# A recurrent scan on five engines: the first sweep written out instead of looped

### What is the reference?

```python
def _L0_ffn_ref(x, W, V, gamma, beta):
    Wx = jnp.einsum('bti,hi->bth', x, W)
    flat = Wx.reshape(B * T, H)
    Wx = ((flat - mean) * jax.lax.rsqrt(var + BN_EPS) * gamma + beta).reshape(B, T, H)
    def step(yt, wx_t):
        yt = jax.nn.sigmoid(wx_t + yt @ V.T)
        return (yt, yt)
    _, ys = jax.lax.scan(step, zeros, jnp.swapaxes(Wx, 0, 1))
    return jnp.swapaxes(ys, 0, 1)

x = x + _L0_conv_ref(_ln_c(x), ...)
t = _to_tokens(x)
t = t + _L0_ffn_ref(_ln_t(t), ...)
x = _from_tokens(t, x)
```

### What does the change do?

For the first sweep (v is a Python 0) every engine's rounds become a Python loop, so the instructions are written out and their waits compare with constants; a repeated sweep (v is a register) still runs the loop. The condition for TensorE's chunk start becomes r == 0, so that it holds in the first round alone as before.

```diff
@@ -3262,8 +3262,13 @@
             return bank[:, 0:GI * K].rearrange("p (b k) -> p b k", k=K)
 
         def rounds(eng, v, do_round):
-            with eng.Fori(0, ROUNDS) as r:
-                do_round(v, r)
+
+            if isinstance(v, int):
+                for r in range(ROUNDS):
+                    do_round(v, r)
+            else:
+                with eng.Fori(0, ROUNDS) as r:
+                    do_round(v, r)
 
         def if_again(eng, sweep, after=None):
 
@@ -3334,8 +3339,12 @@
                 load_t(r + 1, RING - 1)
 
             def sweep(v):
-                with sp.Fori(0, ROUNDS - 2) as r:
-                    round_and_loads(v, r, RING)
+                if isinstance(v, int):
+                    for r in range(ROUNDS - 2):
+                        round_and_loads(v, r, RING)
+                else:
+                    with sp.Fori(0, ROUNDS - 2) as r:
+                        round_and_loads(v, r, RING)
                 round_and_loads(v, ROUNDS - 2, KEPT_FROM)
                 for u in range(RING - 1):
                     store(v, ROUNDS - 1, u)
@@ -3388,8 +3397,12 @@
                     last.then_inc(added, 1)
 
             def sweep(v):
-                with pool.Fori(0, ROUNDS - 1) as r:
-                    do_round(v, r)
+                if isinstance(v, int):
+                    for r in range(ROUNDS - 1):
+                        do_round(v, r)
+                else:
+                    with pool.Fori(0, ROUNDS - 1) as r:
+                        do_round(v, r)
                 do_round(v, ROUNDS - 1)
 
 
@@ -3456,9 +3469,14 @@
                 window(wx_w[u], steps_before(v, r, u))
 
             def wx_rounds(v):
-                with dve.Fori(0, ROUNDS - 1) as r:
-                    for u in range(RING):
-                        do_window(v, r, u)
+                if isinstance(v, int):
+                    for r in range(ROUNDS - 1):
+                        for u in range(RING):
+                            do_window(v, r, u)
+                else:
+                    with dve.Fori(0, ROUNDS - 1) as r:
+                        for u in range(RING):
+                            do_window(v, r, u)
                 for u in range(KEPT_FROM):
                     do_window(v, ROUNDS - 1, u)
                 for n in range(WARM):
@@ -3515,12 +3533,16 @@
 
             def do_round(v, r):
                 for u in range(RING):
-                    window(u % 2, steps_before(v, r, u), 0, isinstance(r, int) and u == 0)
+                    window(u % 2, steps_before(v, r, u), 0, isinstance(r, int) and r == 0 and u == 0)
 
             def sweep(v):
                 do_round(v, 0)
-                with pe.Fori(1, ROUNDS) as r:
-                    do_round(v, r)
+                if isinstance(v, int):
+                    for r in range(1, ROUNDS):
+                        do_round(v, r)
+                else:
+                    with pe.Fori(1, ROUNDS) as r:
+                        do_round(v, r)
 
             sweep(0)
 
```

### Where does the old version spend its time?

The page is one execution under the profiler, slowest core; times in us unless marked ns, Lnnn a source line. Parts: engine busy times, 40 slices in busy tenths (PEclk is TensorE's granted clock), DMA queues, the critical chain, the costliest instruction groups (busy, mean ns, idle before and its releaser), DMA issues.

```text
span 1753.2 us, 31772 instructions
## 1 busy us (share of the span) xinstructions
PE 1612.4 (92%) x8880; PEld 952.9 (54%) x8880; DVE 1416.5 (81%) x4029; ACT 1256.1 (72%) x2826; POOL 1320.5 (75%) x914
## 2 busy tenths in 40 slices
PE   1389999999999999999999999999999999798895
PEld 0134555555555555555555555554555555687774
DVE  8789987888788878887888788888787666797785
ACT  5476887777777777777777777777776555697785
POOL 5659988888888888888888888877788612076656
PEclk9999999999999999999999999999999999898997
DMA  4012343232323222222223222232222136879998
GB/s 156 1 62 83 97 131 99 97 97 88 103 95 102 87 98 97 98 96 97 97 97 98 97 97 97 97 108 85 97 73 85 61 105 244 341 288 407 414 391 333
DMA packets 95566, 240.78 MB, mean 137 GB/s; under 512 B 5776, under 2 KB 72464, under 8 KB 88848
## 3 DMA queue, kind: packets, MB, share of 16 engines
q1 hardware_dynamic: 95376, 238.57, 37.8%
HBM read 137.63 MB, written 100.66 MB: 136 GB/s over the span
## 4 chain that ended last, share of the span: by engine, by line
PE 83%; issue 6%; DVE 5%; ACT 3%; POOL 2%; DMA 0%; DVEq 0%; ACTq 0%; SPq 0%; POOLq 0%
PE bank L2618 60%; PE bank L3510 9%; PE bank L2599 6%; PE bank L2587 3%; PE bank L2606 3%; PE bank L2568 1%; ACT arena L764 1%; DVE st_x L1569 1%; POOL arena L3387 1%; DVE arena L1679 0%; DVE nm_x L1588 0%; ACT side L3409 0%; POOL arena L504 0%; DVE st_t L1704 0%; POOL arena L575 0%
## 5 line engine op out<-in xcount | busy, mean ns | idle before, releaser
L2618 PE MATMUL bank<-arena,side 128*128 128x512 f16 x2592 | 601.5, 385 | 38.4 <-DVE side L1558 28.5
L2618 PE MATMUL bank<-side 128*128 128x512 f16 x2592 | 598.1, 383 | 4.3 <-ACT arena L831 3.1
L2618 PEld LDWEIGHTS bank<-arena,side 128*128 128x128 f16 x2592 | 252.4, 98 | 324.6 <-issue 37.6
L2618 PEld LDWEIGHTS bank<-side 128*128 128x128 f16 x2592 | 252.2, 98 | 284.5 <-ACT arena L831 3.6
L581 POOL TENSOR_TENSOR arena<-arena 128x1024 f32<-128x1024 f32 x62 | 148.7, 2406 | 124.8 <-ACT arena L854 124.7
L867 ACT ACTIVATE arena<-bank,rs_t 128x128 f32<-128x128 f32 x512 | 146.0, 373 | 108.6 <-issue 51.3
L3510 PE MATMUL bank<-side,vt 128*128 128x128 f32 x1112 | 195.8, 327 | 26.1 <-ACT side L3409 23.6
L764 ACT ACTIVATE arena<-arena,nm_x,rk_x 128x128 int16<-128x128 f32 x512 | 203.7, 492 | 10.1 <-DVE nm_x L1588 6.4
L3409 ACT ACTIVATE side<-z,shift 128x128 f32<-128x128 f32 x560 | 187.7, 395 | 31.9 <-DVE z L3442 19.3
L3510 PEld LDWEIGHTS bank<-side,vt 128*128 128x128 f32 x1112 | 171.1, 200 | 50.8 <-ACT side L3409 33.6
L3387 POOL TENSOR_TENSOR arena<-arena,side 128x2048 f32<-128x2048 f32 (+1 forms) x32 | 142.5, 4464 | 62.1 <-ACT side L3409 47.2
(11 more groups left out here) (132 smaller groups left out, 2704.3 us busy)
## 6 DMA issues: line engine op xcount, KB each, us to landing
arena<-in_x_tok SPq DMA_DIRECT2D x64, 512.0 KB, 3.5
arena<-in_x SPq DMA_DIRECT2D x64, 512.0 KB, 4.7
t_scratch<-arena SPq DMA_DIRECT2D x64, 512.0 KB, 3.3
wx_scratch<-arena SPq DMA_DIRECT2D x64, 512.0 KB, 2.9
arena<-t_scratch SPq DMA_DIRECT2D x15, 2048.0 KB, 14.6
out<-arena SPq DMA_DIRECT2D x15, 2048.0 KB, 19.4
arena<-wx_scratch SPq DMA_DIRECT2D x6, 2048.0 KB, 15.4
side<-wx_scratch SPq DMA_DIRECT2D x4, 2048.0 KB, 20.9
```

The source lines that it names most:

```text
L2618: ins = nc.tensor.matmul(by_k(bank[u.pair(k)][:, :]), weights[:, c, g, tap, :], data, start=first and n == 0, stop=n == 3 * TAPS - 1, skip ...
```

### How fast was the old version?

| | |
|---|---|
| median of 3 runs | 1756.69 us |
| the profiled execution's own time | 1755.01 us |
| its span | 1753.2 us |
| mean granted clock of TensorE | 0.982 |
| PE busy | 1612.4 us (92%) |
| DVE busy | 1416.5 us (81%) |
| ACT busy | 1256.1 us (72%) |
| POOL busy | 1320.5 us (75%) |

### Faster or slower?

About level: a run takes 0.42% less time than it did.

The changed kernel takes 1749.04 us (median of 6 runs, 1748.11 to 1751.14) against 1756.87 us (6 runs, 1754.68 to 1757.48). The ratio is 0.9958, with a 95% interval of 0.9948 to 0.9968: faster by 7.8 us. The two profiled executions are closer together than the medians: their own times are 1755.01 and 1750.61 us and their spans 1753.2 and 1748.8 us. So the pair of traces has 4.4 us to explain, not 7.8. The part before the scan, which the change does not touch, took 0.8 us longer in the trace of the changed kernel: VectorE's first operation of the scan starts at 1516.97 us against 1516.13 us. From there to the end of the span the scan takes 231.8 us instead of 237.1 us, 5.2 us less. (Later comparisons gave the kernel before 1757.04 and 1756.03 us.)

A forecast was written before the change was run, and what follows sets the result against it. Transfers were taken to bind behind the second hole, so only DMA idle time could be won: 3.8 us, about 1 us of SyncE's jumps and perhaps 1 us near the end, giving 1751.5 us, range 1744 to 1757 us.

The forecast's parts named there:

- The holes: VectorE's two loop jumps in the scan: no issue for 6.32 + 1.79 and 5.74 + about 2 us, expected to vanish.
- Only a part reaches the end: Behind the second hole transfers bind; only DMA idle time is won, and GpSimd's wait for t grows by the rest.
- The stores: Stores of windows 5 to 7 in the scan, claimed to be issued up to 9 us earlier, keeping the queues supplied.
- The size: Whole kernel: 5 to 6 us gained, 1751.5 us predicted, range 1744 to 1757 us.
- the idle stretch: 10 us of the scan with DMA queues at share 0.62, behind the second hole: 3.8 us idle, to be won.
- the third term: Thin stretches of the DMA queues near the end of the scan: perhaps 1 us to be won.
- The 1 us for SyncE: SyncE's own loop jumps in the scan: about 1 us to be won.
- The way to a slower kernel: Late scan: straight code fetched on full queues, short holes per window on VectorE or TensorE, about 1763 us; slower: chance 0.08.

### Why was the prediction right in its mechanism, and where it was off?

The main cause: VectorE's two jumps back to the head of its loop stopped the compute ring (TensorE, VectorE and ScalarE, each of which waits for the one before it) for about 8 us each, and the change removes them; the DMA queues, full before and after, give back only part of it. With VectorE alone written out the kernel took 1751.06 us (ratio 0.9963); with everything written out but VectorE's loop it took 1756.42 us (0.9995, no gain). With the scan's ten reloads of wx left out, the change was worth 17.55 us (1743.88 to 1726.33 us) instead of 7.8. A hole is called here a stretch in which VectorE issues nothing and waits for nothing that the profile shows.

**The holes: right.** The forecast read 6.32 + 1.79 us and 5.74 + about 2 us of missing issue in VectorE's chain, 16 us in all, and expected both gone in straight code. They went. Where VectorE's loop alone was put back they returned as 5.95, 1.75, 6.02 and 2.00 us. It is the taken jump that costs: in the kernel before, the same branch at 1683.2 us, where the loop ends and it is not taken, left VectorE idle for 0.27 us only. What fills a hole is seen in part: during the first one (1577.7 to 1584.1 us) the queues moved these packets, at a share of 0.97:

```profile
DMA packets 183, 2.53 MB, mean 396 GB/s; under 512 B 27, under 2 KB 27, under 8 KB 27
...
q1 hardware_dynamic: 179, 2.49, 94.0%
q8 instruction: 1, 0.02, 1.0%
q14 instruction: 3, 0.02, 0.9%
```

Four instruction packets fall into these 6.4 us; over the 38 us from 1592 to 1630 us there are four as well. In the 6 us of the second long hole (1631 to 1637 us) there are two, so this sign is weaker there. The Trainium skill, page "Runtime: NRT & Kernel Launch", section "Instruction fetch mechanics", says that a taken branch whose target isn't in the current two-page window has to wait for a DMA fetch of the target page. The trace agrees as far as it goes: VectorE's branch takes 0.06 us, and the first instruction at the head of the loop starts 6.32 us after its end. That the fetch, and not something else in the jump, takes the time was not tried by itself, for instance with a shorter loop body; nor was whether it is shorter on empty queues, since the queues were full at every hole of every run (share 0.92 to 1.05 in the traces of the kernel before, with and without the reloads of wx).

**Only a part reaches the end: right.** The forecast said that full queues bind behind the second hole, that only idle time of the queues can be won (3.8 us, in the stretch from 1660 to 1670 us), and that GpSimd's wait for t grows by the rest. In that stretch the DMA share rose from 0.62 to 0.94, worth 1.53 MB or 3.6 us. In both kernels the transfers issued until then are done at about 1664 us; SyncE's next issue came at about 1667.1 us before (the share had sunk to 0.06) and at 1663.1 us after. GpSimd's waits for t (with those of 5.42 us before window 10's addition, which ended with a load that took 20.3 us, and of 14.10 us before window 12's in the changed kernel, whose load landed at 1700.1 us) rose from 5.42 + 13.33 + 1.57 = 20.3 us to 9.36 + 5.47 + 6.58 + 14.10 + 0.74 = 36.3 us, that is by 16 us, nearly all that the holes had taken. What it did not name is that VectorE would come to wait for wx as well, 6.5 us once.

**The stores: partly wrong.** They were to be issued up to 9 us earlier for windows 5 to 7. Window 5's went from 1614.89 to 1606.62 us, 8.3 us earlier. Those of windows 6 and 7 moved only from 1625.82 to 1623.33 and from 1636.66 to 1634.14 us, 2.5 us each, as SyncE sat on the completion of an earlier store. In the forecast that order of SyncE was seen for window 8 and overlooked for 6 and 7. These 2.5 us sufficed: window 7's store also took 1.4 us less to land (29.0 instead of 30.4 us), was complete 4 us earlier, and the queues did not run dry.

**The size: right for the scan in the traces, too small for the medians.** The forecast added up 3.8 us for the idle stretch, 1 us for SyncE's own jumps and perhaps 1 us near the end, and gave 1751.5 us, 5.2 us off; the median is 1749.04 us, 7.8 us off. In the two traces the scan, counted from VectorE's first operation in it, is 5.2 us shorter (237.1 to 231.8 us). The idle stretch is 3.6 us of this. The part behind GpSimd's last addition is 1.1 us (13.6 to 12.4 us), as the last two stores took 7.8 instead of 9.0 us to land; that has the size of the third term, which was meant for thin stretches of the queues, but the share of the queues there gives no clear gain (0.91, 0.95 and 1.01 from 1710 to 1740 us before, 0.97, 0.97 and 0.94 after). The 1 us for SyncE was too much: it jumps back once, and in the kernel before the head of its loop follows 0.34 us after the branch starts (1602.92 to 1603.26 us); with its loop alone put back the ratio moved from 0.9958 to 0.9962, inside the intervals. That the sum comes so near to the 5.2 us of the scan is thus partly luck. The other 2.6 us of the medians are in no scan of the two traces and stay open. A part of the spread lies before the scan, which began anywhere from 1516.1 to 1518.4 us in the five traces with all transfers.

**The way to a slower kernel: did not come.** It was that straight code, fetched on full queues, makes a short hole in every window. VectorE has no issue wait left in the scan, neither with all engines written out nor with VectorE's code alone.

### What carries over to other kernels?

A loop on an engine that sits in a tight ring can cost what its jump back shows in the chain as "issue", here 6 us and 2 us more, each time; look at which engine's jump it is, as writing out that engine alone gave the gain (1751.06 us against 1749.04 us with all five), while the jumps of the other four took about 0.3 us. Before counting such time as gain, look at the DMA queues behind it. Where their share is 1.0, compute that gets ahead may turn into waits for loads, and then what can be won is what the queues stand idle. The share alone does not decide it: with the reloads of wx left out it was 0.94 to 1.01 as well, and no engine waited for a load. A kernel with some transfers left out shows quickly what a compute change would be worth if they were cheaper.

### What did the runs show that was not expected?

Only VectorE's jump is long. In the kernel before, where all five engines loop, the first instruction at the head of the loop starts 6.4 us after VectorE's branch does (1577.7 to 1584.1 us), but only about 0.3 us after that of each of the other four. Those of TensorE, ScalarE and GpSimd come within 1 us of one of VectorE's branches, on queues as full. The loop bodies differ in length. Between two branches the trace has 291 instructions of VectorE (128 operations, 126 separate waits and some register work), 167 of ScalarE, 35 of GpSimd and 51 of SyncE, but 418 of TensorE's weight loads and waits, whose jump is short all the same. What makes VectorE's long was not tried.

After the first long hole TensorE ran at a granted clock of 0.50 (1.2 GHz) from 1584.4 to 1589.1 us, after it had been busy for 1.16 of the 6.3 us of the hole. In the changed kernel, at work through the same time, it stayed at 1.00 (2.4 GHz).

Straight code on all engines was slightly slower per window. In the two kernels without the reloads of wx, where no load disturbs the pace and between the holes, GpSimd's additions start 10.90 us apart per window with the loops (1603.11 and 1614.01 us) and 11.02 us apart without (1618.53 and 1629.55 us). Over 16 windows that would be at most 1.9 us against the change; the first windows of the sweep are not slower (10.90 us between the additions at 1546.82 and 1557.72 us of the changed kernel). It agrees with the scan of the kernel with VectorE alone written out, which takes 231.1 us against 231.8 us with all five, though that is one trace of each. Its cause is open.
